# An unread bf16 product ahead of each TensorE part of the gate's light units

### What is the reference?

```python
# per batch element (8 elements, one per core), x: 512 x 128
xn = layernorm(x)
# the gate: causal attention, 16 heads of 8
q, k, v = xn @ Wq, xn @ Wk, xn @ Wv
s = softmax(causal(q @ k.T / sqrt(8))) @ v @ Wo + bo
# the layers, 6 times, on y = xn
for i in range(6):
    y = attn_layer(shift_tokens(y), ...) + y      # windowed attention, 16 heads of 64, window 32, rotary
    y = ffn_layer(shift_tokens(y), ...) + y       # layernorm, @ W1, a * gelu(gate), @ W2
out = x + s * silu(y)
```

### What was edited?

Ahead of each part "g_most", "g_first" and "g_second" that stands in the plan before the first layer projection, 14 parts in all (units 8 to 11, and two parts of unit 12), TensorE now waits until the maxima of the first eight units are done and then runs one product of a 128x128 bf16 matrix with 512 bf16 columns into `pj[:, 1, :]`. Nothing reads its output; its operands are constants that are already in SBUF.

```diff
             pe.wait_ge(zero_ready, NZERO)
             pe.wait_ge(edge_ready, 2)
+            def keep_warm(count):
+                for _ in range(count):
+                    mm(pj[:, 1, :], ident_b[:, :], causal[:, 0, :, :].rearrange("p a b -> p (a b)"), start=True, stop=True)
+
             scored, valued = 0, 0
+            projected = 0
             for kind, n, i in plan("pe"):
                 l, t = n // TT, n % TT
+                if kind in ("g_most", "g_first", "g_second") and projected == 0:
+                    pe.wait_ge(f_max_ready, ALONE)
+                    keep_warm(1)
+                projected += kind == "proj"
                 if kind == "g_most":
                     maxima_and_scores(i)
```

### Where does the old version spend its time?

How to read it: one execution, slowest core, us unless ns; L and a number is a source line. 1 busy time by engine, 2 the same in 40 slices (tenths; PEclk the granted TensorE clock), 3 DMA queues, 4 the chain that set the end, 5 groups by cost and what they waited for, 6 DMA issues and landing times.

```text
span 533.2 us, 22527 instructions; the slowest of 8 cores (521.6 to 533.2 us)
## 1 busy us (share of the span) xinstructions
PE 491.7 (92%) x9374; PEld 361.1 (68%) x9374; DVE 395.5 (74%) x715; ACT 347.8 (65%) x668; POOL 321.1 (60%) x357
## 2 busy tenths in 40 slices
PE   0989899987999999999999999998999999999874
PEld 0457666545677777777777777776677777777772
DVE  4334434656689888899888988888888998889433
ACT  1335433535478777787777877787678787777743
POOL 2001321864786687866878668786586867867310
PEclk9989977979899999999999999999999999999976
DMA  7600000105101411024210242102421021210100
GB/s 188 221 2 1 4 2 1 31 1 208 44 3 42 160 43 43 3 82 162 83 42 5 80 161 84 43 11 73 161 81 30 21 81 33 81 33 15 42 2 20
DMA packets 8467, 32.30 MB, mean 61 GB/s; under 512 B 1264, under 2 KB 2672, under 8 KB 7600
## 3 DMA queue, kind: packets, MB, share of 16 engines
q1 hardware_dynamic: 8368, 30.87, 18.1%
HBM read 18.80 MB, written 0.26 MB: 36 GB/s over the span
## 4 chain that ended last, share of the span: by engine, by line
PE 88%; ACT 3%; issue 3%; DVE 2%; DMA 2%; SPq 1%; POOL 0%; POOLq 0%; ACTq 0%; DVEq 0%
PE front L939 24%; PE so L1006 10%; PE tp L1015 8%; PE tq L951 8%; PE front L1038 6%; PE so L977 6%; PE so L845 4%; PE tp L988 4%; PE front L1046 3%; PE so L970 2%; PE front L1026 2%; PE front L800 2%; DMA bo<-in_bo 2%; PE tp L861 1%; PE front L816 1%
## 5 line engine op out<-in xcount | busy, mean ns | idle before, releaser
L939 PE MATMUL front<-wattn,x 128*128 128x512 f32 x288 | 148.2, 609 | 0.0
L383 POOL TENSOR_TENSOR rots<-rots,rn 128x512 f32<-128x512 f32 x96 | 100.0, 1042 | 42.3 <-DVE rn L690 42.3
L666 DVE TENSOR_TENSOR rots<-front,ltable 128x1024 f32<-128x1024 f32 x96 | 115.2, 1219 | 12.9 <-PE tq L951 5.9
L375 POOL TENSOR_TENSOR rots<-rots 128x512 f32<-128x512 f32 x96 | 121.5, 1273 | 0.0
L503 ACT ACTIVATE sq<-front 128x512 f32<-128x512 f32 x96 | 57.3, 597 | 21.1 <-PE front L939 21.0
L1006 PEld LDWEIGHTS so<-pT,vbuf 64*64 64x64 f32 x3072 | 50.9, 137 | 27.9 <-ACT pT L533 23.1
L395 POOL TENSOR_TENSOR p<-p,rinv 128x512 f32<-128x512 f32 x48 | 50.0, 1042 | 28.6 <-DVE rinv L716 28.6
L951 PEld LDWEIGHTS tq<-ident,rots 128*128 128x128 f32 x384 | 43.9, 141 | 29.9 <-issue 17.5
L1006 PE MATMUL so<-pT,vbuf 64*64 64x32 f32 x3072 | 56.5, 222 | 6.2 <-issue 4.0
L405 ACT ACT_TABLE_LOAD x47 | 60.3, 1283 | 1.6 <-PEq L1128 0.8
L951 PE MATMUL tq<-ident,rots 128*128 128x128 f32 x384 | 59.6, 278 | 1.1 <-ACT qT L522 1.0
(11 more groups left out here) (129 smaller groups left out, 794.3 us busy)
## 6 DMA issues: line engine op xcount, KB each, us to landing
wattn<-in_wattn SPq DMA_DIRECT2D x6, 1664.0 KB, 8.2
vbuf<-vbuf SPq DMA_DIRECT2D x24, 384.0 KB, 3.5
wffn<-in_wffn SPq DMA_DIRECT2D x6, 537.5 KB, 6.4
wattn<-in_wattn SPq DMA_DIRECT2D x6, 512.0 KB, 5.0
vbuf<-vbuf SPq DMA_DIRECT2D x18, 128.0 KB, 3.5
vbuf<-in_mask SPq DMA_DIRECT2D x1, 608.0 KB, 7.3
table<-in_table SPq DMA_DIRECT2D x1, 512.0 KB, 15.6
xtok<-in_x SPq DMA_DIRECT2D x1, 256.0 KB, 3.7
```

The source lines that it names most:

```text
L375: nc.gpsimd.tensor_tensor(own, own, other, ALU.add).then_inc(added, 1)
L383: nc.gpsimd.tensor_tensor(r3, r3, rn[:, n % 2, at:at + H // 2].unsqueeze(2).broadcast_to([128, H // 2, DH]), ALU.mult).then_inc(normed, 1)
L666: nc.vector.tensor_tensor(rots[:, qk::2, part].rearrange("p k (h d) -> p k h d", d=DH), src.unsqueeze(1).broadcast_to([128, 2, H // 2, DH] ...
L939: mm(pj[:, i % 2, :], x[:, 128 * t:128 * t + 128], wattn[:, l % 2, 512 * i:512 * i + 512], start=True, stop=True).then_inc(proj_ready, 1)
```

### How long did it take before?

| | before |
|---|---|
| time, median of 3 runs | 533.91 us (533.06 to 534.0) |
| profiled execution, its own time | 535.05 us |
| its span, slowest core (6) | 533.2 us |
| spans of the eight cores | 521.6 to 533.2 us |
| mean granted TensorE clock of the cores | 0.956 to 0.983 |
| TensorE matmul busy, core 6 | 491.7 us (92%) |
| VectorE, ScalarE, GpSimd busy, core 6 | 395.5, 347.8, 321.1 us |
| share of TensorE in the chain that ended last | 88% |

### Did it help?

Slower: a run takes 1.1% more time than it did.

The kernel with the change took 541.50 us (median of 6 executions, 537.8 the lowest) against 533.95 us before; executions with a die at a lower clock are left out of the ratio (the four left of the kernel after took 537.8 to 542.9 us), which is 1.0111 with a 95% interval from 1.0067 to 1.0155: slower, by about 5.9 us.

A forecast was written before the change was run, and what follows sets the result against it. TensorE was taken to bound the light stretch: core 5's span 525.9 + 3.6 us for products = 529.5, plus 1.9 as device time, about 531.4; filled gaps may save a microsecond. Forecast 531.0 us, range 528.0 to 537.3.

The forecast's parts named there:

- TensorE bounds the stretch, and a lag there reaches the end: Light units 8 to 15, ahead of the first layer projection: TensorE busy nearly without a gap, so lag reaches the end.
- The products hold the clock at 2.4 GHz: In the light stretch, a product per part of about 1.3 us should tip the clock into staying at 2.4 GHz.
- The price of one product: Each added full-array product on TensorE in the light stretch: 0.26 us, so 14 cost 3.6 us, nearly all on the path.
- The gain from the clock: Core 6's early clock fall, from 74 us on, was mainly what parted its span from core 5's: 7.3 us.
- The strongest way to the other side: Core 6 falls to 1.2 GHz anyway and products only add: 533.9 + 3.6 = 537.5 us; slower by over 0.2%: 0.24.

### Why was the prediction wrong?

The main cause: a product that uses all 128 rows of TensorE's array doesn't overlap with the light units' products of 32 rows, which otherwise overlap from one part into the next. Put ahead of each part, 14 such products cost the light stretch (from the last scores of 384 columns to the first layer projection) 7.2 us at full clock (21.5 to 28.7 us). The nine that stand between 32-row products cost 6.4 us, 0.7 us each; the five that stand behind full-array work cost 0.8 us. Counted at the 0.32 us that a product takes in its place, 3.5 us of the 6.4 us are overlap that it ends; counted at the 0.22 us that it takes in a row, 4.4 us. The same 14 in one row ahead of unit 8 cost 3.7 us; on 32 rows, with the same 512 columns in the same places, about 1.1 us; on 32 rows with 8 columns 0.1 us; and four of them behind full-array work only 0.6 us, where two fill a wait that was there already. This agrees with the Trainium skill, TensorEngine Tiling (Array Packing), section Key Properties, which says that a change of the tiling mode, and not of the tile alone, drains TensorE. The row on it here is that all 12 instructions of 32 rows start ahead of the full product and no scores until 0.32 us behind its start, so that shifted scores and scores together take 2.05 us in place of 1.20 us. No run separates the change of mode from the rows being taken.

Point by point:

- TensorE bounds the stretch, and a lag there reaches the end: right. In the profiled executions the mean core's light stretch is 5.2 us longer (23.5 to 28.7 us) and its span 8.0 us (526.7 to 534.7 us). Over all executions that could be compared, the mean core's span is 6.7 us longer (527.0 us in 20 of before, 533.7 us in four of after).
- The products hold the clock at 2.4 GHz where four of eight cores had fallen to 1.2 GHz: seen as forecast, in the one execution profiled. No core falls in the stretch with the change. That the columns do it, once the overlap is broken, is shown: with 8 columns in place of 512, all else the same, the clock fell on all eight cores. That 14 full products would also be what is needed with the overlap kept isn't shown: with 512-column products of 32 rows, with four full ones or with 14 in one row, one or two cores of eight fell. With 32-row products of 8 columns, which add next to no work, two of eight fell as well, so one or two in place of four says little.
- The price of one product, 0.26 us from a quarter of a float32 projection, 3.6 us for 14: this step failed, and it decided the outcome. It priced the product by its own columns, and 14 in one row do go at 0.22 us each (3.12 us / 14). The Trainium skill, TensorE: Matmul & The Clock Gate, Part 1, has 0.2157 us from start to start for 512 columns at full clock, and the trace agrees within 4%. But the overlap around it was put at nothing, and in place they cost 0.51 us on the mean, 7.2 us for 14. The timelines of before already had the overlap: an L816 line that starts while an L845 line is under way.
- The gain from the clock, 7.3 us as the difference of the spans of a core that fell (533.2 us) and one that didn't (525.9 us): this failed too. In the stretch itself the fall cost 25.5 - 21.5 = 4.0 us. Of the rest 1.1 us had been lost before the stretch began (58.8 against 57.7 us), and 2.3 us came after it (rounded each). A difference of whole spans holds more than the one fall it was read for.
- Together: forecast was a gain of 7.3 us and a price of 3.6 us; it was 4.0 us, on half of the cores, and 7.2 us, on all. The change loses 3.2 us even on a core whose clock it mends.
- The strongest way to the other side was said to be a clock that falls all the same, 537.5 us. The time went that way and beyond it (541.5 us), but not by that path: the clock held, and the products were too dear.

From the slowest core of before to the slowest of after, the last TensorE instruction ends at 530.5 and 535.6 us, 5.1 us later: 3.2 us are the light stretch (25.5 to 28.7 us), 2.4 us had been lost before it (start at 58.8 and 61.2 us, where an earlier clock fall at 33 to 45 us was longer on the slow core of after, with the same instructions up to there), and 0.5 us came back behind it.

What stays open: from the start of the first projection to the end of the last TensorE instruction the mean core took 442.8 us before and 445.4 us after, in the profiled executions. Some of it is in gaps of TensorE that no row explains. In the kernel after, core 1, the timeline has one at the start of the fourth layer, which the kernel before lacks:

```profile
315.75 1.12 PE L961 MATMUL tq<-ident,rots 128*128 128x128 f32 x4 [2.68 <-issue]
```

Between 310 and 325 us the clock also falls on four cores of the kernel after, for 3.4 to 6.9 us, and on none before. The same count of instructions with next to no work (32 rows, 8 columns) has the gap as well, without such a fall, and took 443.3 us there and no more time in all (ratio 0.9975). So the gap comes with the added instructions, but that it is a loss isn't shown. Part of the 2.6 us is scatter: the profiled execution's mean core is 1.0 us above the mean of the four that could be compared.

### What carries over to other kernels?

A filler product has two prices: its columns, and the overlap that it ends. Where TensorE runs products of 32 rows whose lines overlap in the timeline, a full-array product among them cost about three times the 0.22 us that it takes in a row here; put fillers behind full-array work, in one row, or on the same kind of row group, and time the stretch that holds them before anything else. Size a gain from the clock as the length of the same stretch at both levels, not as a difference of spans.

### What did the runs show of the hardware?

- Products of 32 rows on different sets of rows overlap across parts of the program, with no help from it: 12 instructions of one part's shifted scores and 4 of the next part's scores are interleaved, and the two together take 1.20 us, against 1.83 us with one product of 8 columns on all rows between them.
- The price of one and the same full-array product depends on its place: 0.04 us in a wait, 0.22 us behind full-array transposes, 0.52 to 0.94 us between products of 32 rows.
- Broken overlap is paid twice. With the 8-column products the granted clock went from 1.00 to 0.50 at about 68 us on core 0 and stayed there until about 95 us, while TensorE was busy 5.6 to 6.0 of every 6 us; the stretch took 36.3 us where it had taken 21.5 us. The busy share doesn't tell what clock is granted: it was 5.00 of 5 us at 1.00 with 512 columns, and 6.00 of 6 us at 0.50 with 8.
- 504 columns more in each of these 14 products made the kernel faster, not slower: 1.0111 times the time before against 1.0323 times. The clock then stayed at 2.4 GHz through the light stretch, which took 28.7 us in place of 31.1 to 39.7 us.
